# Score operands stacked on 96 partitions, and the head mix of two units in one step, in a four-layer graph kernel

## The chip, the cores and the metric

The kernel runs on all 8 cores of one Trainium2 chip. The metric is the device time of the slowest core in microseconds (us). Every core runs the same program on four of the 32 graphs; nothing is exchanged between cores.

## What is computed

`x` is 32 graphs of 256 nodes with 256 features; `adj` is one 256 x 256 adjacency matrix for all. Four layers run one after another, each on the normalised and clipped input, each added to its input:

```python
for layer in (L0, L1, L2, L3):
    h = jnp.maximum(_layernorm(x, axis=-1), 0.0)
    x = x + layer(h, adj, ...)
```

L0 is graph attention with one head, L1 graph attention with four heads, an output head and a feed-forward part, L2 a message sum over neighbours. L3, the layer that is changed, is masked attention with 8 heads of 32 features:

```python
q = split_heads(h @ Wq.T + bq); k = split_heads(h @ Wk.T + bk); v = split_heads(h @ Wv.T + bv)
scores = jnp.einsum('bhqd,bhkd->bhqk', q, k) / sqrt(32)
attn = softmax(where(adj == 0, -inf, scores))
out = einsum('bhqk,bhkd->bhqd', attn, v) ... @ Wo.T + bo
```

## The kernel before

Each core holds its four graphs in four slots. A slot has its own SBUF tiles and two PSUM banks, bankA and bankB, and goes through some 130 steps. A step (a name and a number) belongs to one engine: P (TensorE), D (VectorE), A (ScalarE) or G (GpSimd, called POOL in the profile). Steps of the four slots are mixed, so that one slot works while another waits.

The order is made by a planner at build time. `pass_steps` (L124) lists each step's predecessors, `STEPS` and `LONG_STEPS` (L51) their assumed costs in ns, `HOP` the time from one engine to another, `ARRIVE` when loads are assumed to land. `interleave` (L316) is a list scheduler over them; among the steps that are ready it takes the one with the highest rank, which is the chain behind it plus the weights in `URGENT`, `FAVOUR` and `SET_FAVOUR`. Each engine's program is that order, walked by `walk` (L484). It is fixed: an engine executes its steps in it and waits, by semaphore, where one is not ready.

Precision comes from splitting a float32 operand into a rounded high part (type fp32r, which TensorE runs in one pass) and the rest: a product is high x high + high x low + low x high, hence the threefold matmuls in `three` (L1145) and in the score. Matmuls on plain float32 appear as two records each in the trace.

In L3 a *unit* h is two heads of one tile of 128 query rows. Per slot there are 8 units:

- `q`, `k`, `v` (TensorE, helper line L1145) make the projections; `qs` and `qlo` (ScalarE L790, VectorE L1064) split q into QH and QL, `ks` and `klo` (VectorE, L1058 and L1072) split k into KH and KL. These are four quarters of one tile, QK. The 32 features of head `pair * 2 + o` lie on partitions 32 * pair to 32 * pair + 31.
- `score` (L1332): for each of the two heads three matmuls with 32 contraction rows, into a half of bankB each.
- `smax` (VectorE L1083): scale, mask and row maximum; `sprob` (ScalarE L739): exponential and row sum.
- `spturn` (TensorE L1230): four transposes of the 128 x 512 probabilities, again into bankB; `spvals` (ScalarE L748): copy to PT.
- `smix` (L1350): for each of two key tiles and two heads a float32 matmul of PT with VV, into bankA, 32 output partitions each.

Score and turned probabilities share bankB, so in a slot score h+1 waits for smax h, turn h for smax h+1, and score h+2 for spvals h. Behind the 8 units come `rinv`, `oturn` (L1360), `oT`, `onorm` (L1092), `wo` (L1370), `done` (L1098) and the store, which SP (SyncE) issues on L577. SP's queue carries all loads at the start and the four stores.

## Time and profile before

| | us |
|---|---|
| median of 2 runs (281.9, 287.42) | 284.66 |
| the profiled execution | 281.99 |
| its span, first to last instruction | 280.2 |
| TensorE (PE) busy in the span | 246.5 (88%) |
| VectorE (DVE) busy | 200.9 (72%) |
| ScalarE (ACT) busy | 185.2 (66%) |
| GpSimd (POOL) busy | 86.6 (31%) |

The profile is one execution on the slowest core. The spans of the eight cores are 275.4 to 280.2 us, the mean granted TensorE clock is 0.988 to 0.994 of 2.4 GHz. Busy time is a union of intervals. Matmuls are pipelined and their ends are modelled, so for the cost of a group of matmuls the distance from its start to the next group's start is used below. A line number can be that of a helper. The DMA engines move 9.18 MB on SP's queue, nearly all in the first 40 us.

### The profile page before, as it was taken

Reading aid. Unit: us, or ns where it says so; the run is one execution under the profiler, and the core shown is the slowest. Engines: PE = TensorE matmul, PEld = TensorE weight load, DVE = VectorE, ACT = ScalarE, POOL = GpSimd, SP = SyncE. Lnnn points to the kernel's source line nnn. Section 1 sums busy time; section 2 is a strip of 40 time slices with the busy share of each in tenths; the row PEclk is TensorE's granted clock in tenths of the full one; section 3 lists DMA queues with packets and bytes.
Section 4 is the critical chain, followed back from the end, with each engine's and each line's share of the span. In section 5 each row is a group of like instructions: output and inputs, shape, how many; then the busy total and the mean of one; then the engine's idle time right before and its main releaser. Section 6 shows DMA issues by size and latency. Waiting matters only on the chain.

```text
span 280.2 us, 5321 instructions; the slowest of 8 cores (275.4 to 280.2 us)
## 1 busy us (share of the span) xinstructions
PE 246.5 (88%) x1729; PEld 211.8 (76%) x1729; DVE 200.9 (72%) x684; ACT 185.2 (66%) x484; POOL 86.6 (31%) x160
## 2 busy tenths in 40 slices
PE   0078787699999769999999979999989999999984
PEld 0068575588887659998899958998877997988763
DVE  2377999979999999997575495869577765455342
ACT  1257994637889877869643662376767767989850
POOL 3041179102043324040865474575332300000000
PEclk9999999799999999999999997999999999999999
DMA  6799640000000000000000000000000000010012
GB/s 132 172 265 327 119 150 0 1 4 0 0 4 0 0 0 4 1 2 0 0 2 0 1 0 2 1 0 2 1 4 0 2 0 2 2 40 2 0 40 75
DMA packets 8247, 9.52 MB, mean 34 GB/s; under 512 B 536, under 2 KB 7708, under 8 KB 8092
## 3 DMA queue, kind: packets, MB, share of 16 engines
q1 hardware_dynamic: 8220, 9.18, 12.2%
q8 instruction: 14, 0.23, 0.3%
q14 instruction: 13, 0.11, 0.1%
HBM read 8.13 MB, written 1.05 MB: 33 GB/s over the span
## 4 chain that ended last, share of the span: by engine, by line
PE 47%; DVE 18%; issue 14%; ACT 8%; POOL 5%; DVEq 4%; POOLq 3%; ACTq 0%
PE bankA L1145 8%; PE bankB L1332 7%; PE bankB L1145 6%; PE bankB L1230 6%; PE bankA L1350 4%; DVE LG L944 4%; DVE LG L935 3%; PE bankB L1370 3%; PE bankB L1243 2%; POOLq L614 2%; ACT HN L696 2%; DVE EL L814 2%; PE bankA L1265 2%; ACT PR L727 2%; PE bankA L1293 2%
## 5 line engine op out<-in xcount | busy, mean ns | idle before, releaser
L748 ACT ACTIVATE PT<-bankB 128x512 f32<-128x512 f32 x48 | 26.9, 598 | 13.2 <-PE bankB L1230 13.2
L646 POOL TENSOR_TENSOR QK<-EL,ER 128x256 fp32r<-128x256 f32 x24 | 19.6, 838 | 43.5 <-ACT ER L769 43.5
L1230 PE MATMUL bankB<-ident,PR 128*128 128x128 f32 x192 | 27.9, 281 | 3.9 <-ACT PR L727 1.9
L727 ACT ACTIVATE PR<-LG,NMX 128x256 f32<-128x256 f32 x48 | 24.0, 506 | 6.3 <-DVE NMX L944 6.3
L1230 PEld LDWEIGHTS bankB<-ident,PR 128*128 128x128 f32 x192 | 21.4, 142 | 7.8 <-ACT PR L727 2.4
L944 DVE CUSTOM_DVE_ANT_0 LG<-LG,LK 128x256 f32<-128x256 f32 x48 | 23.5, 531 | 1.0 <-ACT LK L719 0.8
L1332 PE MATMUL bankB<-QK 32*128 32x256 f32 x192 | 24.1, 293 | 0.1
L1332 PEld LDWEIGHTS bankB<-QK 32*128 32x128 f32 x192 | 20.0, 184 | 4.2 <-issue 3.5
L610 POOL TENSOR_TENSOR NM<-zero,MV 128x2 f32<-128x2 f32 x20 | 4.5, 227 | 56.0 <-DVE MV L904 56.0
L696 ACT ACTIVATE HN<-X,NMR,RS 128x256 f32<-128x256 f32 x32 | 17.5, 595 | 5.5 <-POOL NMR L615 5.5
L1083 DVE CUSTOM_DVE_ANT_0 LK<-bankB,mask 128x256 f32<-128x256 f32 x32 | 12.0, 421 | 10.7 <-PE bankB L1332 10.4
L719 ACT ACTIVATE LK<-LG 128x512 f32<-128x512 f32 x24 | 15.0, 631 | 6.2 <-DVE LG L935 6.1
L1083 DVE CUSTOM_DVE_ANT_0 LG<-bankB,mask 128x256 f32<-128x256 f32 x32 | 12.1, 421 | 9.3 <-PE bankB L1332 9.0
L1246 PE MATMUL bankA<-VAL,PT 128*128 128x256 f32 x64 | 15.3, 385 | 1.8 <-ACT PT L748 1.8
L1243 PE MATMUL bankA<-PT,VAL 128*128 128x256 f32 x64 | 15.1, 382 | 1.8 <-DVE LG L935 1.6
L739 ACT ACTIVATE PR<-LK,SMX 128x256 f32<-128x256 f32 x32 | 15.9, 510 | 0.0
L739 ACT ACTIVATE PR<-LG,SMX 128x256 f32<-128x256 f32 x32 | 15.9, 510 | 0.0
L1350 PE MATMUL bankA<-PT,ET 128*32 128x128 f32 x256 | 15.0, 278 | 1.0 <-ACT PT L748 1.0
L1243 PE MATMUL bankB<-PT,VAL 128*128 128x256 f32 x64 | 15.1, 379 | 0.0
L901 DVE BATCH_NORM_STATS2 ST<-X 128x6 f32<-128x256 f32 x32 | 12.0, 416 | 4.2 <-DMA X<-in_x 3.4
L613 POOL TENSOR_TENSOR RS<-VE,minus_half 128x2 f32<-128x2 f32 x20 | 13.9, 696 | 2.9
L1246 PEld LDWEIGHTS bankA<-VAL,PT 128*128 128x128 f32 x64 | 11.7, 190 | 4.1 <-ACT PT L748 2.5
(225 smaller groups left out, 762.1 us busy)
## 6 DMA issues: line engine op xcount, KB each, us to landing
X<-in_x SPq DMA_DIRECT2D x4, 256.0 KB, 9.3
ET<-in_L_gnn_W_heads SPq DMA_DIRECT2D x4, 256.0 KB, 7.8
ET<-in_L_gnn_a_heads SPq DMA_DIRECT2D x1, 1024.0 KB, 10.0
ET<-in_L_gnn_W_out SPq DMA_DIRECT2D x1, 1024.0 KB, 12.9
out_dram<-ET SPq DMA_DIRECT2D x4, 256.0 KB, 2.2
VAL<-in_L_gnn_W SPq DMA_DIRECT2D x1, 512.0 KB, 9.0
LK<-in_adj SPq DMA_DIRECT2D x1, 256.0 KB, 4.6
VAL<-in_L_gnn_W SPq DMA_DIRECT2D x1, 256.0 KB, 4.8
```

Source lines behind the costliest of these rows:

```text
L696: ins = act.activation(HN[s][:, t, :], src[s][:, t, :], f, bias=NMR[s][:, t:t + 1], scale=RS[s][:, t:t + 1])
L727: ins = act.activation(PR[s][:, t, :], LG[s][:, t, :], ACT.Exp, bias=NMX[s][:, t:t + 1], scale=-1.0, accum_out=SUM[g % 2][s][:, t:t + 1])
L739: ins = act.activation(PR[s][:, o, :], SG[h % 2][s][:, o, :], ACT.Exp, bias=SMX[h % 2][s][:, o:o + 1], scale=-1.0, accum_out=SUM3[s][:, t, ...
L748: act.activation(PT[s][:, :, :], two(bank), ACT.Copy).then_inc(pvals_up[s], 1)
L944: ins = dve.tensor_tensor_reduce(out=LG[s][:, t, :], in0=LG[s][:, t, :], in1=LK[s][:, t, :], scale=-SLOPE[g], scalar=3.0e38, op0=ALU.add, ...
L1083: ins = dve.tensor_tensor_reduce(out=SG[h % 2][s][:, o, :], in0=bankB[s][:, o * N:(o + 1) * N], in1=mask[:, h % T, :], scale=-SCALE, scala ...
L1145: last = pe.matmul(bank, stat(a, k), mov(b, k), start=(n == 0), stop=(n == len(ops) - 1))
L1230: last = pe.transpose(bank[:, j * N + t * P:j * N + (t + 1) * P], PR[s][:, t, j * P:(j + 1) * P], ident[:, :])
L1243: last = pe.matmul(gm_bank(s, g)[:, t * N:(t + 1) * N], VAL[s][:, j, c:c + P], PT[s][:, j, :], start=(j == 0), stop=(j == T - 1))
L1246: last = pe.matmul(bankA[s][:, t * D:(t + 1) * D], PT[s][:, j, t * P:(t + 1) * P], VAL[s][:, j, 0:D], start=(j == 0), stop=(j == T - 1))
L1332: last = pe.matmul(bankB[s][:, o * N:(o + 1) * N], a[s][r:r + DH, o, t * P:(t + 1) * P], b[s][r:r + DH, o, :], start=(n == 0), stop=(n == 2))
L1350: last = pe.matmul(bankA[s][r:r + DH, c:c + P], VV[s][:, j, d:d + DH], PT[s][:, j, o * P:(o + 1) * P], start=(j == 0), stop=(j == T - 1), ...
```

## The change

**Score.** Behind the split of q and k, 24 DMAs per slot, issued by SP in four new steps `put` 0 to 3 of six each, copy 64 KB each from SBUF to SBUF: for every head QH, QH and QL are stacked on 96 partitions of QS, and KH, KL and KH on 96 partitions of KS. The sum of the three products is then one contraction over 96 rows, and a unit has two matmuls instead of six. Puts 0 and 1 carry heads 0 to 3 (semaphore `first_in`), puts 2 and 3 heads 4 to 7 (`second_in`).

**Mix.** The units are numbered differently (`unit`), so that units 2n and 2n+1 are two pairs of heads of the same row tile. Their turned probabilities go to PT and PT2, and one `smix` does both: eight matmuls that go round four groups of 32 output columns.

**Buffers.** QS lies where QK was, KS on ER, VV on HN, RIB on X. HH shares its address with PR3 (the probabilities of L3), KL with X, QH with PT2, KH with PR; QL is new. So klo waits for POOL's bias sum (X free), the first sprob for v (HH free), and the second spvals for all 24 DMAs (QH free). The columns of Wq and Wk are paired in another way. The build asks for a smaller DMA scratch.

**Order.** All assumed costs, hops, arrivals and weights of the planner are new; SP becomes its fifth engine, and two terms are added: `beside` (with `BESIDE = 0` it has no effect) and `SHARED`/`LOUD`, by which some VectorE steps take longer while certain GpSimd steps run. So the order of all engines changes.

```diff
-         "vs": ("A", 478), "score": ("P", 646), "smax": ("D", 686), "sprob": ("A", 986), "spturn": ("P", 434),
-         "spvals": ("A", 478), "smix": ("P", 479), "onorm": ("D", 620), "oturn": ("P", 434), "oT": ("A", 478),
+         "vs": ("A", 478, 588), "score": ("P", 270, 400), "smax": ("D", 691, 777), "sprob": ("A", 985, 1088),
+         "spturn": ("P", 440, 601), "spvals": ("A", 478, 597), "smix": ("P", 580, 700), "onorm": ("D", 600, 692),
+         "put": ("S", 2700, 4700)}
...
-ARRIVE = {"adjf": 4050, "split0": 4780, "dots0": 5510, "bob": 8180, "split1": 16300, "dots1": 19220, "split5": 22860,
+ARRIVE = {"adjf": 3900, "split0": 11800, "dots0": 11800, "bob": 15000, "split1": 26900, "dots1": 29300, "split5": 34300,
...
+BESIDE = 0
+TOGETHER = 2613721
+LOUD = ("elo", "gb", "gain", "lo1", "lo5")
+SHARED = {"logit": 0.45, "pnorm": 0.45, "elast": 0.5, "elu": 0.15, "dots5": 0.6, "dots1": 0.6}
...
+    add(("put", 0), ("qlo", 0))
+    add(("put", 1), ("klo", 0), ("put", 0))
+    add(("put", 2), ("put", 1))
+    add(("put", 3), ("put", 2))
     for h in range(H3):
-        add(("score", h), ("smax", h - 1) if h else ("klo", 0), ("spvals", h - 2) if h > 1 else None)
+        add(("score", h), ("smax", h - 1) if h else ("put", 1), ("put", 3) if h == H3 // 2 else None, ("spvals", h - 2) if h > 1 else None)
...
+def unit(h):
+
+    return PAIR * (h // (PAIR * T)) + h % PAIR, h // PAIR % T
...
+        HH, PR3 = at_one_address("HH", "PR3", [K, N])
+        KL, X = at_one_address("KL", "X", [T, D])
...
+        QH, PT2 = at_one_address("QH", "PT2", [T, N])
+        QL = per_slot("QL", [T, N], f32r)
...
+        KH, PR = at_one_address("KH", "PR", [T, N])
...
+                def put(s, n):
+
+                    heads_in = (first_in, second_in)[n // 2]
+                    if n == 0:
+                        sp.wait_ge(taken[s], T_QUERY)
+                    if n == 1:
+                        sp.wait_ge(taken[s], T_KEY)
+                    stack, parts = ((QS, (QH, QH, QL)), (KS, (KH, KL, KH)))[n in (1, 2)]
+                    for i in (2 * (n // 2), 2 * (n // 2) + 1):
+                        heads = slice(2 * PAIR * (n // 2) + i % 2, 2 * PAIR * (n // 2) + i % 2 + PAIR + 1, PAIR)
+                        for b, part in enumerate(parts):
+                            sp.dma_start(stack[s][b * DH:(b + 1) * DH, heads, :].bitcast(f32),
+                                         part[s][i * DH:(i + 1) * DH, :, :].bitcast(f32)).then_inc(heads_in[s], 16)
...
+                    if h == 0:
+                        act.wait_ge(product[s], V)
...
+                    if r == GATS + 1:
+                        act.wait_ge(second_in[s], 16 * PUTS)
+                    side = PT2 if r > GATS and (r - GATS) % 2 else PT
...
                 def klo(s, _):
 
+                    dve.wait_ge(xb_up[s], 3)
...
                     if h == 0:
-                        pe.wait_ge(taken[s], T_KEY)
+                        pe.wait_ge(first_in[s], 16 * PUTS)
...
+                    if h == H3 // 2:
+                        pe.wait_ge(second_in[s], 16 * PUTS)
...
                     for o in range(PAIR):
-                        for n, (a, b) in enumerate(((QH, KH), (QH, KL), (QL, KH))):
-                            last = pe.matmul(bankB[s][:, o * N:(o + 1) * N], a[s][r:r + DH, o, t * P:(t + 1) * P],
-                                             b[s][r:r + DH, o, :], start=(n == 0), stop=(n == 2))
+                        head = pair * PAIR + o
+                        last = pe.matmul(bankB[s][:, o * N:(o + 1) * N], QS[s][0:STACK, head, t * P:(t + 1) * P],
+                                         KS[s][0:STACK, head, :], start=True, stop=True)
...
                 def smix(s, h):
 
-                    pe.wait_ge(pvals_up[s], GATS + h + 1)
+                    pe.wait_ge(pvals_up[s], GATS + 2 * h + 2)
...
                     for j in range(T):
-                        for o in range(PAIR):
-                            d = (pair * PAIR + o) * DH
-                            r, c = d % P, d // P * N + t * P
-                            last = pe.matmul(bankA[s][r:r + DH, c:c + P], VV[s][:, j, d:d + DH], PT[s][:, j, o * P:(o + 1) * P],
+                        for n in range(2 * PAIR):
+                            d = (h // T * 2 * PAIR + n) * DH
+                            r, o = n * DH, n % PAIR
+                            last = pe.matmul(bankA[s][r:r + DH, c:c + P], VV[s][:, j, d:d + DH],
+                                             (PT, PT2)[n // PAIR][s][:, j, o * P:(o + 1) * P],
                                              start=(j == 0), stop=(j == T - 1), tile_position=(0, r))
```

## Rows read from the trace of the kernel before

**Rows 1.** Busy time by stretch, profiled core: PE, PEld, DVE, ACT, POOL; clock; DMA.
```profile
0.00:30.00 30.00, 14.12 (x85) 12.21 (x86) 16.09 (x55) 14.61 (x35) 6.44 (x24) 1.00 0.87 221
30.00:110.00 80.00, 69.92 (x374) 58.20 (x374) 74.56 (x266) 60.77 (x147) 27.10 (x38) 0.98 0.07 20
110.00:187.00 77.00, 74.64 (x474) 67.84 (x473) 56.74 (x165) 44.95 (x112) 38.32 (x67) 0.98 0.00 1
187.00:240.00 53.00, 52.10 (x444) 44.31 (x445) 36.33 (x131) 36.96 (x106) 14.70 (x32) 1.00 0.01 2
240.00:268.00 28.00, 28.00 (x299) 23.35 (x299) 13.04 (x63) 24.21 (x81) 0.00 (x0) 1.00 0.03 11
268.00:280.20 12.20, 7.71 (x61) 5.92 (x59) 4.14 (x7) 3.74 (x9) 0.00 (x0) 1.00 0.19 66
```

**Rows 2.** The same view of ScalarE's fullest ten us.
```profile
250.00:260.00 10.00, 10.00 (x109) 8.39 (x108) 4.30 (x22) 9.70 (x33) 0.00 (x0) 1.00 0.01 2
```

**Rows 3.** Groups by line: busy us, mean ns, idle before.
```profile
L1332 PE MATMUL bankB<-QK 32*128 32x256 f32 x192 | 24.1, 293 | 0.1
...
L944 DVE CUSTOM_DVE_ANT_0 LG<-LG,LK 128x256 f32<-128x256 f32 x48 | 23.5, 531 | 1.0 <-ACT LK L719 0.8 <-issue 0.2
...
L1350 PE MATMUL bankA<-PT,ET 128*32 128x128 f32 x256 | 15.0, 278 | 1.0 <-ACT PT L748 1.0
...
L1083 DVE CUSTOM_DVE_ANT_0 LG<-bankB,mask 128x256 f32<-128x256 f32 x32 | 12.1, 421 | 9.3 <-PE bankB L1332 9.0 <-issue 0.3
```

**Rows 4.** TensorE timeline, one unit: start us, duration, engine, line, operation.
```profile
186.56 0.28 PE L1145 MATMUL bankA<-wvl,HH 128*128 128x256 f32 x1
186.68 0.28 PE L1145 MATMUL bankA<-wvh,HL 128*128 128x256 f32 x1
186.89 0.97 PE L1332 MATMUL bankB<-QK 32*128 32x256 f32 x6
187.79 0.66 PE L1156 MATMUL bankB<-ident,HN 128*128 128x128 f32 x4
```

**Rows 5.** TensorE timeline, two and three units side by side.
```profile
210.50 1.32 PE L1332 MATMUL bankB<-QK 32*128 32x256 f32 x12
211.75 0.66 PE L1350 MATMUL bankA<-PT,ET 128*32 128x128 f32 x16
212.34 0.66 PE L1156 MATMUL bankB<-ident,HN 128*128 128x128 f32 x4
...
240.02 1.92 PE L1332 MATMUL bankB<-QK 32*128 32x256 f32 x18
241.88 1.07 PE L1350 MATMUL bankA<-PT,ET 128*32 128x128 f32 x24
242.88 1.29 PE L1230 MATMUL bankB<-ident,PR 128*128 128x128 f32 x9
```

**Rows 6.** Busy time of L739 alone, then of L748, from 187 us.
```profile
187.00:280.20 93.20, 33.53 (x128) 1.00 0.04 13
...
187.00:280.20 93.20, 17.76 (x32) 1.00 0.04 13
```

**Rows 7.** SP timeline: start us and duration of an issue.
```profile
0.72 0.43 SPq L540 DMA_DIRECT2D X<-in_x  x1
1.21 0.46 SPq L545 DMA_DIRECT2D LK<-in_adj  x1
```

**Rows 8.** What SP waited for: us, times, longest.
```profile
SPq L577 <- DVE ET L1098: 241.2, 4, 211.9
```

**Rows 9.** DMA issues: KB each, median us from issue to landing.
```profile
out_dram<-ET SPq DMA_DIRECT2D x4, 256.0 KB, 2.2
...
LK<-in_adj SPq DMA_DIRECT2D x1, 256.0 KB, 4.6
```

**Rows 10.** VectorE timeline: qlo, then klo.
```profile
193.97 0.85 DVE L1064 SCALAR_TENSOR_TENSOR QK<-bankA,bcol,QK 128x256 fp32r<-128x256 f32 x2
...
195.67 0.88 DVE L1072 SCALAR_TENSOR_TENSOR QK<-bankB,bcol,QK 128x256 fp32r<-128x256 f32 x2
```

More of the change, by code:

```diff
@@ new lines @@
+SHARED = {"logit": 0.45, "pnorm": 0.45, "elast": 0.5, "elu": 0.15, "dots5": 0.6, "dots1": 0.6}
+FAVOUR = (5645093, 6081673, 3563746, 5749398)
+URGENT = {"relu": 50254293, "elast": 44707145, "gain": 41983432, "eT": 41567139, "put": 39770847,
+          "qlo": 38306847, "ehi": 36717249, "lo": 36527874, "pnorm": 29006643, "coef": 27907519,
+          "expo": 27642417, "eturn": 27435315, "sdp": 26888871, "x1": 26486897, "pvals": 26262470,
+          "pturn": 26240652, "ks": 26028603, "x0": 18534135, "down": 15938108, "score": 15822980,
+          "smix": 14000570, "elu": 13762104, "spturn": 13749664, "self": 13701604, "x2": 13429879,
+          "qs": 12796334, "leak": 12258763, "elo": 12251181, "edge": 11615651, "k": 9836638,
+          "v": 9742241, "prob": 9718286, "nbr": 9348277, "oT": 4880948, "msg": 4591130, "wo": 3642238,
+          "q": 2815237, "vals": 2343750, "stats": 1883754, "onorm": 1335855, "sd": -1330991,
+          "spvals": -2812865, "rinv": -3951037, "done": -4814325, "mix": -5292489, "sprob": -6741872,
+          "norm": -6947369, "dst": -7664103, "mhi": -8490026, "proj": -9857081, "klo": -10487512,
+          "gb": -15689609, "mlo": -16622035, "smax": -16648289, "up": -20133170, "ysum": -21173187,
+          "turn": -22055339, "hi": -28116117, "oturn": -28922217, "logit": -43178605, "vs": -48020375}
@@ L313, in arrives, with beside, share @@
     return ARRIVE.get(name, 0)
+def beside(a, b):
+    if a is None or a[0] == b[0] or a[1][0] != b[1][0]:
+        return 0
+    pairs = a[1][1] // T, b[1][1] // T
+    apart = pairs[0] != pairs[1] if a[1][0] == "score" else a[1][0] == "smix" and pairs[0] % 2 != pairs[1] % 2
+    return BESIDE if apart else 0
+def share(step):
+    return SHARED.get(step[0], 0)
 def interleave(after):
@@ L339, in interleave @@
     for _ in after:
-        start, e = min((max(free[e], min(able[e].values())), e) for e in "PDAG" if able[e])
+        start, e = min((max(free[e], min(able[e].values())), e) for e in "PDAGS" if able[e])
         x = max((y for y in able[e] if able[e][y] <= start), key=rank)
+        start = max(able[e][x], free[e] - beside(last[e], x))
         del able[e][x]
-        free[e] = start + times(x[1])[0] + ISSUE[e]
+        last[e] = x
+        busy = times(x[1])[0]
+        late[x] = share(x[1]) * max(0, min(loud - start, busy / (1 - share(x[1]))))
+        if x[1][0] in LOUD or busy > 2000 and e == "G":
+            loud = start + busy
+        free[e] = start + busy + late[x] + ISSUE[e]
         began[x] = start
@@ L577, in store @@
                     sp.dma_start(rows(out, s), XO[s]).then_inc(stored[s], 16)
-                walk({"done": store})
+                walk({"put": put, "done": store})
                 for s in range(SLOTS):
```

108 lines of the change are left out of this document (51 added, 57 removed), and 22 rows, old and new, of the table STEPS.

## The prediction

> **What bounds the kernel now.** I read the busy time by stretch first [rows 1]; it ends at 280.2 us, the span of the profiled core. That execution took 281.99 us, so 1.8 us lie around the span. The two timed runs are 281.9 and 287.42 us with a median of 284.66; the profiled execution agrees with the lower one, and my sum is made against 281.99 us. About 2% is what a measurement of this kernel can tell from no change.
>
> TensorE's part differs by stretch. From 0 to 30 us the inputs arrive and it works 14.1 us. From 30 to 110 us VectorE is the fuller engine (74.6 of 80 us, TensorE 69.9). From 110 to 268 us TensorE hardly rests: 74.6 of 77, 52.1 of 53, 28.0 of 28. The last 12.2 us are an ending chain. The six stretches add up to 246.5 us of TensorE. The attention layer (the score, mask, exponential, turn and mix steps of L3) starts at 187 us and fills the rest. There a second engine comes close: ScalarE does 24.2 of 28 us, and in its fullest 10 us 9.70 [rows 2].
>
> So a microsecond taken from TensorE between 187 and 240 us is worth a microsecond, as ScalarE has 16 us of room (37.0 of 53). One taken between 240 and 268 us is worth less, because ScalarE then sets the pace.
>
> **Score: six short matmuls become two.** A unit (two heads of one row tile) issues six 32-row matmuls now. The timeline gives the pitch, from one group's start to the next one's: 187.79 - 186.89 = 0.90 us for one unit alone and 211.75 - 210.50 = 1.25 us for two units of different slots side by side; three together take 241.88 - 240.02 = 1.86 us at most and 1.60 at least, mean 1.72 [rows 4, 5]. There are 12 groups of one unit (10.8 us), 4 of two (5.0) and 4 of three (6.9): 22.7 us for 32 units, against a busy time of 24.1, in which overlapping ends are modelled [rows 3].
>
> No row shows a 96-row matmul. The nearest are the 128-row ones of 256 columns, with starts 0.12 us apart [rows 4]. Two of them make 0.24 us a unit, the low bound. The high bound adds what a 32-row group pays beyond 6 x 0.12: 0.90 - 0.72 = 0.18 us, so 0.42. I take 0.24, as 96 rows are nearer to 128 than to 32: 32 x 0.24 = 7.7 us, a saving of 15.0 (9.3 at the other bound).
>
> The Trainium skill bears on that 0.18 us: TensorEngine Tiling (Array Packing), Key Properties, says that changing the tiling mode drains the engine. 96 rows fit only its untiled 128-row mode, so by the page no drain is left around the scores, 7.7 us; were the drain kept it would be 13.4 us. The row at 186.68, 0.21 us ahead of the score group where 0.12 is usual [rows 4], agrees.
>
> **Mix: four column groups instead of two.** By the same pitches the 32 units take 14.4 us now (busy 15.0 [rows 3]), 0.45 each. Two units whose heads lie in different column groups, side by side, took 212.34 - 211.75 = 0.59 us [rows 5]; this is the pattern of the new step, eight matmuls over four column groups. The high bound is two thirds of three units' 1.00 us (242.88 - 241.88), 0.67; the low one 0.45, if eight cost what four do. I take 0.59, the row of the same pattern: 16 x 0.59 = 9.4 us, a saving of 5.0 (3.7 to 7.2). TensorE thus loses 20.0 us of 246.5. The turns are untouched.
>
> **Where this lands.** From 187 to 240 us there are 18 units of score in 12.9 us and 12 of mix in 5.1; new 4.3 and 3.5: **-10.2 us**, all on the path. From 240 to 268 us 14 and 17 units take 9.8 and 6.9; new 3.4 and 5.0, so TensorE needs 19.7 of 28 us. But ScalarE's exponentials and copies cost (33.5 + 17.8) / 32 = 1.60 us a unit by busy time [rows 6], and its 24.2 us at the 97% of its best stretch take 25.0 us: **-3.0 us**, not -8.3.
>
> **The DMAs.** Each slot gets 24 transfers of 64 KB on SP's queue, which waits only for the four stores after the loads, 241.2 us in all [rows 8]. An issue costs 0.50 us (starts 0.72, 1.21 [rows 7]); the low bound is what the first one itself lasted, 0.43 us. No row shows an SBUF-to-SBUF transfer; landing is bounded by 2.2 us (the store, on an idle queue) and 4.6 (the second load [rows 9]); the queue is idle, so I take 2.2. The first put may go when qlo is done (194.82), the second when klo is done (196.55) [rows 10]. SP is then issuing until 194.82 + 6.0 = 200.8, and the first score may start at 203.0, 6.5 us after klo instead of at once; with the low issue cost it is 5.6, with a landing of 4.6 it is 8.9. The second twelve land 6 us later, at 209.0. Behind them wait score 4 and, less obviously, the second spvals on ScalarE, because PT2 lies on QH. From the first score to that copy lie two rounds of score, mask, exponential and turn, some 4 to 5 us, so ScalarE may stand for 1 to 2 us a slot, with every other slot's copies queued behind it. What hides the 6.5 us is the other slots' work (52.1 of 53 us). The last slot has the least of it. I take **+2 us** in all, bounds 0 and +26 (4 x 6.5, no cover). The new waits of klo (for the bias sum on POOL) and of the first sprob (for v) are for things finished some us earlier: nothing while POOL has 38 us idle in 187 to 240 as now. The moved buffers, the other pairing of the weights' columns and the smaller DMA scratch add no instruction: nothing.
>
> **The refitted order.** Every engine's order is recomputed with other costs, so all steps move. Within attention, units can move from the last 28 us, full on ScalarE, to the 53 us before. From 187 us on TensorE would have 87.8 - 20.0 = 67.8 us of work and ScalarE 64.9 (37.0 + 24.2 + 3.7). TensorE's at 95% with 4.5 us of ending chain is 75.9 us, against the 93.2 - 13.2 = 80.0 already counted: up to -4. In the first 110 us VectorE has 5.4 us idle after 30 us, and the reduction of L944 takes 531 ns a time where the same form on L1083 takes 421 [rows 3]: 48 x 0.11 = 5.3 us, lost where POOL works too (the new planner has a term for it). Up to -10.7, and the loss from a worse order may be as big as the gain. I take **-4** for attention, as both engines leave that room, and **-4** for the start, less than half.
>
> **Sum.** 280.2 - 10.2 - 3.0 + 2 - 4 - 4 = 261.0 us of span, plus 1.8: 262.8, say **263 us**. Its own range is 255 to 272.
>
> **Rivals.**
> *The order finds all the room.* TensorE's work is 226.5 us and its idle time, 33.7 now, falls to 24 by the 8 to 10 us at the start: 250.5 + 1.8 = 252 us. For it: TensorE idles 15.9 of the first 30 us, where the order in the code expected W0 (its dots0) at 5.5 us. Against: VectorE stays at 93% from 30 to 110 us. Chance 0.20.
> *ScalarE and the chain take it back.* Only -10.2 remains, and +2 for the waits: 280.2 - 8.2 + 1.8 = 274 us. For it: 9.70 of 10 us [rows 2]. Against: ScalarE's 16 us of room before 240. Chance 0.15. The Trainium skill speaks of this against the change: the same page, PSUM Bottleneck, says that tiling speeds up TensorE but not the emptying of PSUM, which may become the bottleneck. Applied to all of attention it gives this rival's 274 us; the trace agrees for the last 28 us alone.
> *The 96-row matmul keeps its drain.* 5.7 us of the saving go, at most: 268 us. Chance 0.05.
> *TensorE waits in its order for the puts* (the other side). The queue is strict: a score placed ahead of its data holds every slot's work. Exposed at all four slots it costs 26 us and only the 20 us of TensorE work are gained: 281.99 + 6 = 288 us. It is slower than no change from 5 us a slot, and by 2% from 6.4. For it: the wait is new and long. Against: it needs no cover at any slot, where TensorE has other slots' work in 98% of the stretch. Chance 0.06.
> The forecast itself has 0.54.
>
> The range reaches from the best order to the third case: 250 to 276 us, with 0.08 left out below and 0.11 above. Faster by over 2% (below 279 us, 276 with the ordinary doubt of the 274 us case): 0.87. Within 2%: 0.07. Slower: 0.06.
>
> **What would show it.** L1332's successor: 64 matmuls, starts 0.12 apart, each unit 0.24. Mix groups 0.56 to 0.62 us, 16 of them. ScalarE above 90% in the last 30 us with TensorE below. SP's issues 0.4 to 0.5 us apart and 12 of them ahead of the first score. TensorE busy near 226 us, idle 33 to 38. Wrong would be: TensorE's waits named DMA adding to over 8 us, issues over 0.6 us, or a span over 274 us with TensorE's work reduced as said.

## The result, and the profile after

The changed kernel takes **286.23 us** (median of 43 runs, 283.24 to 298.5) where the kernel before takes 284.87 (42 runs). The ratio is 1.0059, with a 95% interval of 1.0038 to 1.0081: no gain, rather half a per cent of loss. The forecast was 263 us, its range 250 to 276. Medians are of all executions; ratios leave out those in which one die of the chip ran at a lower granted clock and longer.

The profiled execution took 286.79 us, its span is 285.0. Busy time by stretch, in the columns of [rows 1]:

```profile
0.00:30.00 30.00, 13.49 (x82) 12.77 (x83) 14.88 (x53) 13.26 (x31) 5.44 (x22) 1.00 0.88 215
30.00:110.00 80.00, 72.11 (x388) 58.84 (x387) 73.02 (x267) 60.74 (x146) 26.31 (x39) 0.98 0.10 23
110.00:187.00 77.00, 73.92 (x465) 66.34 (x464) 58.99 (x172) 47.10 (x116) 41.77 (x71) 1.00 0.01 4
187.00:240.00 53.00, 43.88 (x366) 37.46 (x364) 33.12 (x121) 37.62 (x108) 13.11 (x29) 0.94 0.39 93
240.00:268.00 28.00, 21.85 (x194) 16.78 (x194) 12.42 (x55) 18.80 (x62) 0.00 (x0) 0.88 0.22 56
268.00:285.00 17.00, 10.70 (x112) 7.94 (x112) 6.37 (x21) 8.38 (x24) 0.00 (x0) 1.00 0.14 47
```

Up to 187 us TensorE has done 159.5 us of work, before it was 158.7: the start, for which the forecast gave 4 us, gave 0.8. From 187 us on it has 76.4 us of work in 98.0 us, where it had 87.8 in 93.2. So 11.4 us of work are gone and 16.2 us of idle time have come (21.6 against 5.4), which is the 4.8 us by which the span is longer. ScalarE did not fill up either: 18.8 of 28 us where it had 24.2 [rows 1]. The granted clock has fallen as well, to 0.94 and 0.88 where it was 1.00.

Who takes the place of TensorE stands in the page's chain that ended last (shares of the span, by engine):

```profile
PE 25%; DVE 22%; SPq 18%; ACT 10%; issue 10%; DVEq 6%; DMA 5%; POOL 2%; POOLq 1%; ACTq 0%
```

SyncE's queue carries 18% of the chain; by line 16% is L634, the transfer of `put`, and 2% the loads at the start. Its timeline at the beginning, start and duration of issues (x2: two of them in one row), and at the end:

```profile
183.77 1.38 SPq L634 DMA_DIRECT2D QK<-QH  x2
185.19 0.60 SPq L634 DMA_DIRECT2D QK<-QL  x1
185.83 1.24 SPq L634 DMA_DIRECT2D QK<-QH  x2
187.11 0.60 SPq L634 DMA_DIRECT2D QK<-QL  x1
...
251.74 0.60 SPq L634 DMA_DIRECT2D QK<-QL  x1
```

Three issues take from 185.19 to 187.11, so one starts every 0.64 us. The 96 of them need 61.4 us, one after another, and they run from 183.8 to 252.3, with 7 us of pauses in those 68.6. The order was laid out for 2.70 us per six, 0.45 each (the entry of `put` in the diff). The landing time is short and no trouble:

```profile
ER<-KH SPq DMA_DIRECT2D x32, 64.0 KB, 2.0
```

What is late because of it, in the timelines of TensorE (scores at 208.94 and 241.13, behind idle times in brackets) and of ScalarE (the second copy of a slot, which waits for all 24 transfers), and a stretch of TensorE behind the first stall:

```profile
208.94 1.22 PE L1402 MATMUL bankB<-ER,QK 96*128 96x256 f32 x4 [2.10 <-DMA ER<-KH]
...
211.70 0.41 PE L1362 MATMUL bankA<-HH,adjT 128*128 128x256 f32 x1
211.91 0.41 PE L1362 MATMUL bankA<-HL,adjT 128*128 128x256 f32 x1
...
241.13 0.51 PE L1402 MATMUL bankB<-ER,QK 96*128 96x256 f32 x2 [3.48 <-DMA ER<-KH]
...
254.63 0.48 PE L1402 MATMUL bankB<-ER,QK 96*128 96x256 f32 x2 [2.29 <-ACT PT L816]
```

```profile
245.21 0.60 ACT L816 ACTIVATE PT<-bankB 128x512 f32<-128x512 f32 x1 [5.95 <-DMA QK<-QL]
...
253.88 1.08 ACT L816 ACTIVATE PT<-bankB 128x512 f32<-128x512 f32 x2 [1.72 <-DMA QK<-QL]
```

The two direct waits of TensorE are 5.6 us and ScalarE's are 7.7; the wait at 254.63 is ScalarE's own stall handed on. Behind the stall at 208.94 matmuls of 256 columns start 0.21 us apart, where [rows 4] have 0.12: TensorE runs at the lower of its two clock levels for a while (0.77 granted from 210 to 220 us). Taken half a microsecond at a time, the granted clock is 0.50 from about 207.7 to 214.5 us, from 241.9 to 245.3 and from 255.5 to 258.9. The first fall comes within the idle time of 2.10 us (one of 1.14 lies just ahead of it), the others shortly behind the idle times of 3.48 and 2.29. So each of the three stalls comes with some microseconds of half clock besides the idle time.

The mix is as costed, the score is not quite. The kernel of a later experiment has the same operations and few waits; its TensorE timeline (L1413 is the score, L1308 the turn, L1431 the mix), at full clock:

```profile
220.77 0.40 PE L1413 MATMUL bankB<-BOTH 96*128 96x256 f32 x2
221.01 0.60 PE L1308 MATMUL bankB<-ident,PR 128*128 128x128 f32 x4
...
237.89 0.48 PE L1413 MATMUL bankB<-BOTH 96*128 96x256 f32 x2
238.21 0.60 PE L1308 MATMUL bankB<-ident,PR 128*128 128x128 f32 x4
238.75 0.64 PE L1431 MATMUL bankA<-PT,HN 128*32 128x128 f32 x16
239.32 0.50 PE L1413 MATMUL bankB<-BOTH 96*128 96x256 f32 x2
...
258.22 0.48 PE L1413 MATMUL bankB<-BOTH 96*128 96x256 f32 x2
258.64 0.65 PE L1431 MATMUL bankA<-PT,HN 128*32 128x128 f32 x16
```

A mix step of sixteen records (eight matmuls, two units) takes 0.57 us to the next start. A unit's two 96-row matmuls take 0.24, 0.32 and 0.42 us here. Of the 32 units in this trace, 20 stand alone and are followed before their own modelled end: six take 0.24 us (all behind matmuls of a projection or of the message sum), eight 0.31 to 0.34, and six 0.40 to 0.42 (five of them ahead of a mix). Their mean is 0.32 us, where the forecast has 0.24.

### The profile page after: what moved, and what is told of

Its sections match the earlier page's. It is cut to its first block, busy times and chain, and to the rows that moved or that the text cites. A ratio compares the mean times of both kernels' runs of the same rounds, so it can differ in the third digit from the quotient of the medians.

```text
span 285.0 us, 5169 instructions; the slowest of 8 cores (276.8 to 285.0 us)
## 1 busy us (share of the span) xinstructions
PE 235.9 (83%) x1601; PEld 200.1 (70%) x1601; DVE 198.8 (70%) x684; ACT 185.9 (65%) x484; POOL 86.6 (30%) x160
## 3 DMA queue, kind: packets, MB, share of 16 engines
q1 hardware_dynamic: 15892, 15.48, 22.2%
## 4 chain that ended last, share of the span: by engine, by line
PE 25%; DVE 22%; SPq 18%; ACT 10%; issue 10%; DVEq 6%; DMA 5%; POOL 2%; POOLq 1%; ACTq 0%
SPq L634 16%; PE bankA L1214 4%; PE bankB L1299 4%; DMA bob<-in_L_gnn_bo 3%; PE bankB L1214 3%; DVE LG L1003 3%; DVE EL L882 3%; DVE LG L1012 2%; ACT PT L816 2%; ACT PR L790 2%; PE bankB L1441 2%; PE bankA L1334 2%; SPq L594 2%; PE bankB L1402 2%; DVE PR L1049 2%
## 5 line engine op out<-in xcount | busy, mean ns | idle before, releaser
L816 ACT ACTIVATE PT<-bankB 128x512 f32<-128x512 f32 x48 | 28.1, 593 | 17.3 <-PE bankB L1299 9.1
L1299 PE MATMUL bankB<-ident,PR 128*128 128x128 f32 x192 | 30.4, 285 | 9.3 <-DVE SMX L1152 3.9
L1299 PEld LDWEIGHTS bankB<-ident,PR 128*128 128x128 f32 x192 | 21.8, 143 | 15.6 <-issue 8.5
L709 POOL TENSOR_TENSOR QK<-EL,ER 128x256 fp32r<-128x256 f32 x24 | 19.4, 829 | 39.8 <-ACT ER L837 39.8
L790 ACT ACTIVATE PR<-LG,NMX 128x256 f32<-128x256 f32 x48 | 23.9, 505 | 2.5 <-DVE NMX L1012 2.5
L1402 PE MATMUL bankB<-ER,QK 96*128 96x256 f32 x64 | 16.1, 342 | 9.2 <-DMA ER<-KH 5.6
L1152 DVE CUSTOM_DVE_ANT_0 LG<-bankB,mask 128x256 f32<-128x256 f32 x32 | 12.3, 421 | 14.6 <-PE bankB L1402 13.9
L1012 DVE CUSTOM_DVE_ANT_0 LG<-LG,LK 128x256 f32<-128x256 f32 x48 | 20.9, 481 | 1.8 <-ACT LK L782 1.5
L1152 DVE CUSTOM_DVE_ANT_0 LK<-bankB,mask 128x256 f32<-128x256 f32 x32 | 12.3, 421 | 13.7 <-PE bankB L1402 11.5
L1402 PEld LDWEIGHTS bankB<-ER,QK 96*128 96x128 f32 x64 | 11.0, 214 | 11.6 <-DMA ER<-KH 6.1
L1315 PE MATMUL bankA<-VAL,PT 128*128 128x256 f32 x64 | 16.8, 410 | 1.6 <-ACT PT L816 1.5
L1315 PEld LDWEIGHTS bankA<-VAL,PT 128*128 128x128 f32 x64 | 12.4, 201 | 4.1 <-ACT PT L816 2.3
L1003 DVE SCALAR_TENSOR_TENSOR LG<-bankA,SD,mask 128x256 f32<-128x256 f32 x32 | 13.8, 476 | 1.8 <-PE bankA L1285 1.4
```

The lines of the kernel that those rows point to most:

```text
L790: ins = act.activation(PR[s][:, t, :], LG[s][:, t, :], ACT.Exp, bias=NMX[s][:, t:t + 1], scale=-1.0, accum_out=SUM[g % 2][s][:, t:t + 1])
L816: act.activation(side[s][:, :, :], two(bank), ACT.Copy).then_inc(pvals_up[s], 1)
L1003: ins = dve.scalar_tensor_tensor(LG[s][:, t, :], dst_bank(s, g)[:, 0:N], SD[s][:, t, h:h + 1], mask[:, t, :], ALU.add, ALU.add)
L1012: ins = dve.tensor_tensor_reduce(out=LG[s][:, t, :], in0=LG[s][:, t, :], in1=LK[s][:, t, :], scale=-SLOPE[g], scalar=3.0e38, op0=ALU.add, ...
L1152: ins = dve.tensor_tensor_reduce(out=SG[h % 2][s][:, o, :], in0=bankB[s][:, o * N:(o + 1) * N], in1=mask[:, unit(h)[1], :], scale=-SCALE, ...
L1299: last = pe.transpose(bank[:, j * N + t * P:j * N + (t + 1) * P], (PR if r < GATS else PR3)[s][:, t, j * P:(j + 1) * P], ident[:, :])
```

## The experiments

**1. Is it the issues, or the bytes?** Three kernels in the changed kernel's own order, step for step. The first moves the same bytes in a third of the issues. It leaves out the stacking of high and low parts (it copies 96 rows as they lie), so its scores are of other data.

```diff
-                        for b, part in enumerate(parts):
-                            sp.dma_start(stack[s][b * DH:(b + 1) * DH, heads, :].bitcast(f32),
-                                         part[s][i * DH:(i + 1) * DH, :, :].bitcast(f32)).then_inc(heads_in[s], 16)
+                        sp.dma_start(stack[s][0:3 * DH, heads, :].bitcast(f32),
+                                     parts[0][s][0:3 * DH, :, :].bitcast(f32)).then_inc(heads_in[s], 16)
```

> Puts with the same bytes in a third of the transfers: one transfer of 96 partitions (192 KB) in place of three of 32 (64 KB), 32 issues in place of 96. It leaves out the stacking of the high and low parts: all 96 rows are copied from the first 96 rows of QH or KH, so the scores are of other data; the matmuls keep their shapes. Theory A (SyncE's queue bounds the attention stretch: 96 issues of 0.64 us one after another are 61 us, where the order was laid out for 43): the queue needs 20 to 25 us, TensorE's waits on the transfers (11.7 us in the changed kernel) go, and the time falls to 262 to 272 us. Theory B (bytes or contention of the transfers: 6 MB more moved in SBUF, landing late, VectorE and ScalarE slowed): nothing changes, 285 to 288 us. Theory C (the transfers are not late, the refitted order and ScalarE bound the end): 283 to 288 us.

Measured: 275.3 us, ratio to before 0.9655 (0.9591 to 0.9719). The 11.7 us of waits in that text add the rows of weight loads and of matmuls, which tell of the same stalls; it is 5.6 us. The second cuts each transfer in two:

```diff
+                            for c in (slice(0, N // 2), slice(N // 2, N)):
+                                sp.dma_start(stack[s][b * DH:(b + 1) * DH, heads, c].bitcast(f32),
+                                             part[s][i * DH:(i + 1) * DH, :, c].bitcast(f32)).then_inc(heads_in[s], 16)
```

> The same computation and the same bytes with each transfer cut into two of half the columns: 192 issues of 32 KB in place of 96 of 64 KB. Theory A: the queue needs 192 x 0.64 = 123 us from 184 us on, so the last half of the heads can begin only at about 307 us and the time is 320 to 345 us. Theory B (bytes): 285 to 290 us, since the bytes are the same. Theory C: 283 to 290 us.

Measured: 346.9 us, ratio 1.2175 (1.2049 to 1.2301). SyncE's timeline (four issues of 32 KB from 205.91 to 208.43, so 0.63 each at half the bytes) and the score's line in the page's groups:

```profile
205.91 2.48 SPq L635 DMA_DIRECT2D QK<-QH  x4
...
208.43 1.21 SPq L635 DMA_DIRECT2D QK<-QL  x2
```

```profile
L1403 PE MATMUL bankB<-ER,QK 96*128 96x256 f32 x64 | 18.1, 381 | 54.8 <-DMA ER<-KH 42.8
```

In the kernel with 32 issues of 192 KB SyncE's timeline has

```profile
225.01 2.54 SPq L633 DMA_DIRECT2D ER<-KH  x4
```

so an issue costs 0.63 to 0.64 us with 32, 64 or 192 KB in it. Theory A predicted 320 to 345 us for twice the issues, 2 us short of the measured time, and theory B at most 290. Bytes and contention are out. The time of the first kernel is, however, 3 us above theory A's bound: issues alone do not explain all of the miss.

A layout in which one transfer takes two row groups of one operand gave no result. The third kernel is the whole computation with half the issues. The stacks of q and k are laid side by side in SBUF (head by head: QS, QS, KS, KS), and their four sources too, so that one transfer of 128 KB takes q's and k's rows of a row group:

```diff
+                    for i in (2 * g, 2 * g + 1):
+                        for b, w in enumerate((slice(0, 3, 2), slice(0, 4, 3), slice(1, 3))):
+                            sp.dma_start(BOTH[s][b * DH:(b + 1) * DH, 4 * i:4 * i + 4, :].bitcast(f32),
+                                         four[i * DH:(i + 1) * DH, w, :, :].bitcast(f32)).then_inc(heads_in[s], 16)
```

> The whole computation of the changed kernel with its own order kept step for step, and half the issues at the same bytes: Q's and K's rows of one row group go in one transfer of 128 KB (48 issues on SyncE, all behind klo), which the stacks and their sources laid side by side in SBUF make possible. Theory A (the issues, 0.64 us each whatever they carry, are what takes the gain): 48 x 0.64 = 31 us of queue, the transfer waits of TensorE go from 11.7 us to 2 or less, and the time is 272 to 278 us, near the 275.3 of the run with 32 fat transfers, and under the kernel before. Rival B (bytes): 285 to 288 us. Rival E (the run with 32 fat transfers was fast because its copied data let the clock or the engines run otherwise, not because of the issues): 283 us or more. If waiting for klo with Q's rows too costs as much as the issues save: 281 to 285 us.

Measured: **274.68 us, ratio to before 0.9648 (0.9597 to 0.9698)**: 3.5% faster than the kernel before and 11.6 us faster than the changed one. Its transfers, and its stretches from 187 us on:

```profile
BOTH<-FOUR SPq DMA_DIRECT2D x48, 128.0 KB, 2.4
```

```profile
187.00:240.00 53.00, 47.68 (x409) 40.77 (x407) 36.61 (x137) 41.47 (x123) 12.39 (x28) 0.97 0.56 124
240.00:268.00 28.00, 22.56 (x255) 17.14 (x254) 13.57 (x55) 22.68 (x71) 0.00 (x0) 1.00 0.04 14
...
187.00:272.60 85.60, 71.33 (x665) 58.52 (x663) 51.03 (x193) 64.15 (x193) 12.39 (x28) 0.98 0.38 87
```

TensorE no longer waits for a transfer anywhere in attention, and its clock is back at 0.97 and 1.00. Of the 12.4 us that the span loses (285.0 to 272.6), 5.1 are TensorE's busy time (76.4 to 71.3 us) and 7.3 are idle time (21.6 to 14.3). Of the 5.1, 1.3 were done before 187 us (160.8 us against 159.5); the rest are the same matmuls, with a clock of 0.98 in place of 0.93.

**2. Other ways round the queue.** K's 48 transfers on GpSimd, first with an order laid out anew for it, then with the changed kernel's own order:

```diff
+                def kput(s, n):
+                    if n == 1:
+                        pool.wait_ge(taken[s], T_KEY)
...
+                            pool.dma_start(stack[s][b * DH:(b + 1) * DH, heads, :].bitcast(f32),
+                                           part[s][i * DH:(i + 1) * DH, :, :].bitcast(f32))
```

> The same computation and the same 96 transfers, Q's 48 issued by SyncE and K's 48 by GpSimd, which is busy for 13 of the 53 us from 187 to 240. Theory A (it is one queue's issue rate): SyncE needs 31 us, and if GpSimd issues one in 0.6 to 1.0 us, the time is 268 to 277 us. If GpSimd needs over 1.3 us an issue, its 48 take over 62 us and nothing is won: 285 to 300 us, with ScalarE's waits on GpSimd's NMR longer. Rival B (contention of the transfers): 285 to 288 us whatever the issue time.

> The changed kernel with its own order kept step for step, and K's 48 transfers issued by GpSimd in their places in that order (Q's 48 stay on SyncE). The earlier run with two queues had a new order as well; in it GpSimd's issues stood 0.53 us apart and landed 2.2 us later. Theory A (one queue's 61 us is what takes the gain): SyncE needs 31 us and GpSimd 25, about what the run with 32 fat transfers had, so 270 to 277 us. Rival (GpSimd's issues push back its NMR and bias steps, for which ScalarE waits): 279 to 286 us. Rival B (contention of the transfers): 285 to 288 us.

Measured: 305.4 us (ratio 1.0777, 1.0656 to 1.0898) with the new order, 286.9 us (1.0082, 1.0048 to 1.0116) with the old one. GpSimd issues faster than SyncE (0.53 us a start), and no transfer is late any more. But GpSimd has work of its own. Its timeline in the first of the two kernels, and the second one's stretch and ScalarE's first wait:

```profile
196.33 1.06 POOL L728 DMA_DIRECT2D ER<-KH  x2
197.38 0.54 POOL L728 DMA_DIRECT2D ER<-KL  x1
```

```profile
187.00:240.00 53.00, 40.99 (x338) 34.90 (x335) 32.02 (x118) 34.13 (x99) 38.06 (x76) 0.94 0.42 103
```

```profile
ACT HN L774 <- POOL NMR L680: 31.5, 14, 5.5
```

GpSimd is busy for 38.1 of 53 us instead of 13.1, and ScalarE waits 31.5 us for its NMR, against 18.3 in the changed kernel (from 180 us on 13.7 against 3.7). The queue is relieved and the normalisation is late instead. That is the named rival. The Trainium skill (DMA: Bandwidth & Descriptors, Issuing engines are not separate DMA queues) says that issuing from several engines saves only the issuing time, "which is usually small relative to the DMA itself". Here one issue is 0.64 us against 2.0 to the landing, and 96 of them are 61.4 us on one engine; the trace does not agree that it is small.

Half the puts (heads 4 to 7 stacked by 48 transfers, heads 0 to 3 with the old six matmuls):

```diff
+                        if pair < 2:
+                            for n, (a, b) in enumerate(((QH, KH), (QH, KL), (QL, KH))):
```

> The same computation with half the puts: heads 4 to 7 are stacked (48 transfers of 64 KB), heads 0 to 3 keep the six matmuls of 32 rows straight from QH, QL, KH, KL and wait for no transfer; mix as in the changed kernel. Theory A (the queue is what takes the gain): 48 x 0.64 = 31 us of queue lie beside the first half of the heads, TensorE's and ScalarE's waits on transfers go, TensorE does 32 x 0.5 = 16 us less half of that gained: 270 to 277 us. If the order and ScalarE set the end whatever the queue does: 279 to 286 us.

Measured: 291.6 us, ratio 1.0311 (1.0165 to 1.0458). No score waits for a transfer, yet it is slower. This one has a new order too, and leads to the next question.

**3. What is the order worth?** The planner with the one entry put right, then the planner's tables and weights over the old scores and mix, then over the old scores with the new mix:

```diff
-          "put": ("S", 2700, 4700)}
+          "put": ("S", 3840, 5900)}
```

> The changed kernel with one entry of the planner's table put right: a group of six transfers is counted with 3.84 us (6 x 0.64) in place of 2.70, so the order of all engines is laid out anew. The 96 issues stay. Theory A with a fixed queue cost: an order that knows the queue can win back only what the surprise cost; the planner's own arithmetic says 5.5 us less than the present order under true costs: 279 to 284 us, and the queue's 61 us stay as the floor. Rival D (only the wrong entry was the trouble, the queue itself would be hidden): 265 to 272 us. Rival C (the order does not matter or gets worse): 285 to 290 us.

> The order alone: the kernel before, with the planner, its weights and its tables of the changed kernel (score and mix steps at their old costs). If the refitted order is worth what the forecast gave it (4 us and up to 4 at the start): 276 to 281 us. If the order is neutral: 283 to 286 us. If the new weights fit only the new costs: 286 to 292 us.

> The mix part alone: the head mix of two units in one four-column-group step, the scores as before (six matmuls of 32 rows a unit, no puts), the order laid out by the changed planner for these costs. The forecast's term for the mix is 5.0 us of TensorE in the attention stretch, half of it on the path, and 4 us for the refitted order: 276 to 281 us if both hold. If only the mix's own saving is real: 281 to 283 us. Rival (the refitted order is worse than the old one, as the run with the corrected put cost, 295 us, hints): 285 to 292 us.

Measured: 295.3 us (ratio 1.0361, 1.0283 to 1.0440), 294.0 us (1.0405, 1.0274 to 1.0536) and 296.6 us (1.0475, 1.0272 to 1.0677). None of the five orders that the new planner laid anew comes near the kernel before: these three, the half of the puts (291.6) and the new order with two queues (305.4). For three of them the same steps were measured in another order too, so that the order alone is to blame: the corrected table (295.3 against 286.2), the two queues (305.4 against 286.9) and the old steps (294.0 against 284.9). The half of the puts has no such twin, and its cause stays open. The new mix with the old scores came out no worse than the same steps in the changed kernel's own order (296.6 against 304.9, below). The first of the three differs from the changed kernel by one truer number and is 9 us slower. Its stretch from 268 us on, and that of the order alone:

```profile
268.00:310.00 42.00, 15.62 (x108) 10.87 (x100) 5.56 (x18) 6.81 (x19) 0.00 (x0) 0.76 0.04 13
```

```profile
268.00:310.00 42.00, 22.16 (x146) 16.01 (x144) 7.32 (x26) 11.61 (x34) 0.00 (x0) 0.87 0.04 13
```

TensorE has 15.6 and 22.2 us of work left at 268 us, the kernel before 7.7 [rows 1], and the granted clock is down. That the weights are fitted to one cost table is likely and not shown. But a part of the change can't be priced by a kernel whose order is laid out anew. From here on every kernel keeps an order as it stands. The reverse, the stacked scores in the order of before (puts right behind qlo and klo, old mix):

```diff
+            if y[1] == ("qlo", 0):
+                order.append((y[0], ("put", 0)))
+            if y[1] == ("klo", 0):
+                order += [(y[0], ("put", n)) for n in (1, 2, 3)]
```

> The score part alone in the order of the kernel before: scores stacked by 96 transfers of SyncE, placed right behind qlo and klo, the mix as before, every other step where it was. TensorE has 15 us less work. The old order puts a slot's first score at its klo, so nothing covers the 12 issues and the landing. Theory A: the queue's 61 us from about 188 us on end near 250 us, and the scores of the last slots hold all slots' work behind them on TensorE: 290 to 310 us. If the forecast's sum without the refit were right (saving 13, waits 2): 271 to 276 us.

Measured: 307.5 us, ratio 1.0792 (1.0749 to 1.0835). TensorE's largest wait:

```profile
PE bankB L1367 <- DMA ER<-KH: 23.9, 4, 6.5
```

Four slots, 6.5 us at the longest, 23.9 in all: nearly the forecast's upper bound of 26 us for the DMAs. The waits cost more than their length, though. The forecast priced this case at 288 us; it is 307.5. One thing that came with them is the clock:

```profile
187.00:240.00 53.00, 37.41 (x250) 31.40 (x249) 27.83 (x96) 26.91 (x73) 15.60 (x34) 0.84 0.27 67
240.00:268.00 28.00, 18.07 (x136) 14.99 (x136) 9.02 (x37) 11.77 (x36) 0.00 (x0) 0.76 0.42 101
```

In the changed kernel's order TensorE's waits for transfers are 5.6 us.

**4. What is each part worth in one and the same order?** The score part undone (no transfers, six matmuls a unit):

```diff
-                        last = pe.matmul(bankB[s][:, o * N:(o + 1) * N], QS[s][0:STACK, head, t * P:(t + 1) * P],
-                                         KS[s][0:STACK, head, :], start=True, stop=True)
+                        for n, (a, b) in enumerate(((QH, KH), (QH, KL), (QL, KH))):
+                            last = pe.matmul(bankB[s][:, o * N:(o + 1) * N], a[s][r:r + DH, o, t * P:(t + 1) * P],
+                                             b[s][r:r + DH, o, :], start=(n == 0), stop=(n == 2))
```

> The changed kernel with its own order kept step for step, and the score part undone: no transfers, six matmuls of 32 rows a unit from QH, QL, KH, KL, the first score waiting for klo alone; the new mix stays. TensorE has 15 us more work, SyncE 61 us less. If the stacking's saving and its queue cancel as theory A has it (13 us gained, 11 to 13 lost): 284 to 289 us. If the transfers cost more than they gain: under 283 us. If the stacking is still worth much in spite of the queue: 291 us or more.

> The score part undone in the changed kernel's own order once more (no transfers, six matmuls of 32 rows a unit), since its times lay between 300.8 and 318.3 us and give no ratio. Against the merged transfers (274.7 us) TensorE has 15 us more work. If a microsecond of score is seen as in the run with doubled scores (5.2 of 7.7 us, 0.68): 15 x 0.68 = 10 us more, 285 us. If all of it is seen: 290 us. Over 295 us: the six-matmul scores cost more than their own length in this order.

Measured: 300.8 to 318.3 us the first time, which gives no ratio, and 304.9 us the second, ratio 1.0659 (1.0520 to 1.0798). Its cores differ by the clock that they were granted, so one number would mislead. Core 7 and then core 4 of one execution:

```profile
187.00:240.00 53.00, 50.95 (x429) 42.69 (x429) 31.85 (x118) 35.15 (x104) 9.59 (x22) 1.00 0.01 2
240.00:268.00 28.00, 25.49 (x234) 19.84 (x235) 11.87 (x52) 19.15 (x62) 0.00 (x0) 0.94 0.03 11
268.00:287.10 19.10, 12.40 (x124) 9.16 (x122) 6.46 (x20) 8.46 (x24) 0.00 (x0) 1.00 0.12 42
```

```profile
240.00:268.00 28.00, 27.09 (x194) 20.51 (x193) 9.48 (x44) 16.63 (x53) 0.00 (x0) 0.68 0.03 11
268.00:306.10 38.10, 31.76 (x198) 23.33 (x198) 10.00 (x34) 13.88 (x40) 0.00 (x0) 0.63 0.06 22
```

Core 7, near full clock, ends at 287.1 us; core 4, for 66 us at 0.68 and 0.63, ends at 306.1. The like of it is core 7 of the merged kernel, in the same order:

```profile
187.00:270.10 83.10, 69.42 (x660) 56.90 (x660) 50.49 (x190) 63.61 (x192) 11.23 (x25) 1.00 0.38 87
```

It ends at 270.1 us, so in this order the stacked score is worth 17.0 us near full clock, with 19.4 us less of TensorE's work (88.8 to 69.4). That is more than the 15.0 forecast, because nearly all units stand alone here, where six matmuls cost 0.90 us [rows 4]; in the kernel before 20 of the 32 stand in twos and threes [rows 5]. The rest of the 30 us between the medians (304.9 and 274.7) goes with the clock; why the clock fell so far on some cores stays open.

The mix part undone, in the changed kernel and in the merged one:

```diff
-                    for j in range(T):
-                        for n in range(2 * PAIR):
+                    for u, j in ((0, 0), (0, 1), (1, 0), (1, 1)):
+                        for n in range(u * PAIR, u * PAIR + PAIR):
```

> The changed kernel with its own order kept step for step, and the mix part undone: each step still mixes two units, but one after the other, with two column groups at a time as before. TensorE has 5 us more work. Theory A: TensorE stands 9 us a pass for scores whose transfers are late, so most of the 5 us falls into time it had idle: 286 to 289 us. By the forecast (half of it on the path): 289 to 291 us.

> The kernel with merged transfers and the mix part undone (two column groups at a time, 5 us more of TensorE), which prices the new mix where no transfer is late. By the forecast some 2.5 us of it are on the path: 277 us. Theory F: 275 to 277 us. If TensorE sets the pace: 279 to 280 us.

Measured: 287.8 us (ratio 1.0117, 1.0056 to 1.0178) against 286.2, and 275.7 us (0.9673, 0.9633 to 0.9712) against 274.7. The medians differ by 1.5 and 1.0 us and the intervals overlap in both pairs: the new mix is worth some 1 us, with or without the queue, and it is not told from nothing.

**5. What holds the other 12 us?** In the merged kernel, one engine's work at a time. 16 copies moved from ScalarE to VectorE; 16 more copies on ScalarE; each score done twice:

```diff
+                    if h % 2:
+                        dve.wait_ge(pturned[s], GATS + h + 1)
...
+                        dve.tensor_copy(PT2[s][:, :, :], two(bankB[s])).then_inc(pvals_up[s], 1)
...
+                    if r > GATS and (r - GATS) % 2:
+                        act.activation(SPARE[s][:, :, :], two(bank), ACT.Copy)
...
-                    for o in range(PAIR):
+                    for o in (0, 1, 0, 1):
```

> The kernel with merged transfers (274.7 us), its order kept, and the copy of every second turned unit (16 copies of 0.59 us, those into PT2) made by VectorE instead of ScalarE, in its place in the order. From 227 to 247 us ScalarE was busy 19.7 of 20 us and VectorE 11.8. Theory F (what is left beside the queue is ScalarE's pace in the last 45 us): ScalarE loses 9.5 us, some 5 of them where it is full, and the time is 268 to 271 us. Theory G (no engine's rate but the chain of each slot from klo to its output, and the order): VectorE's masks come later by the copies, 274 to 279 us.

> The kernel with merged transfers and 16 more copies of 0.59 us on ScalarE, each ahead of a copy into PT2 and written where nobody reads (9.5 us of added work). Theory F: most of it is seen, 6 to 9 us more, 281 to 284 us. Theory G (ScalarE has room, 21 us of the last 85 idle): 1 to 4 us more, 276 to 279 us.

> The kernel with merged transfers and each unit's two score matmuls done twice (64 more matmuls, 7.7 us more of TensorE at a pitch of 0.12 us). Theory F: TensorE has 12 us of room from 187 us on, so 1 to 3 us more, 276 to 278 us. If TensorE still sets the pace, or if each score lies on the chain of its slot: 6 to 8 us more, 281 to 283 us.

Measured: 281.4 us (ratio 0.9849, 0.9784 to 0.9915), 280.8 us (0.9856, 0.9806 to 0.9906), 279.9 us (0.9818, 0.9772 to 0.9864). From 187 us to the end, in that order:

```profile
187.00:281.10 94.10, 76.75 (x675) 62.90 (x674) 62.15 (x211) 57.50 (x177) 13.38 (x31) 0.92 0.35 80
```

```profile
187.00:279.50 92.50, 74.77 (x672) 60.54 (x671) 52.03 (x195) 71.19 (x209) 13.09 (x29) 0.96 0.36 81
```

```profile
187.00:278.90 91.90, 78.95 (x739) 67.19 (x738) 52.26 (x195) 64.44 (x193) 13.38 (x31) 0.97 0.35 81
```

ScalarE's added work is 7.0 us (71.19 - 64.15), and 6.1 are seen. TensorE's is 7.6 (78.95 - 71.33), and 5.2 are seen, though both engines had 14 and 21 us idle. Taking 6.7 us from ScalarE and giving VectorE 11.1, where it had 34 us idle, costs 6.7 us. A part of each figure is clock, which differs from core to core (0.92, 0.96 and 0.97 in the rows above, 0.98 in the merged kernel). Among the cores whose mean granted clock is 0.985 or more, the median span is 270.0 us in the merged kernel and 273.6, 274.2 and 275.5 in the three: 3.6 us for the moved copies, 4.2 of 7.0 for ScalarE's added work, 5.5 of 7.6 for TensorE's. So neither theory F nor the claim that there is room holds. No engine's total is the bound. A score, a mask, an exponential, a turn and a copy follow one another in each slot, and every engine runs them in a fixed order. A microsecond put on ScalarE or TensorE is seen for the larger part. Whether the slots' chains or the fixed order hold it, these runs do not separate. The chain that ended last in the merged kernel hops between engines (start, duration, what):

```profile
242.62 0.25 PE bankB L1413 x2
243.08 0.42 DVE LG L1161
243.51 0.34 DVE LG L1161
244.00 0.63 PE bankB L1308 x4
...
261.01 1.09 ACT PR L813 x4
```

What was not tried is an order laid for the merged transfers.

## Why the prediction was wrong

**The result.** 263 us forecast, 286.2 measured, outside the range. Two steps failed, of nearly equal size: the price of the DMAs, 11.6 us (286.2 to 274.7), and what attention was to gain, most of the other 11.9 (274.7 to 262.8). Of the stated signs, TensorE's waits for DMA stayed under 8 us (5.6); the issues over 0.6 us and the span over 274 us (285.0) came, with TensorE's work at 235.9 us where about 226 was forecast.

**The DMAs: the first step that failed.** "I take +2 us in all, bounds 0 and +26". The issue was taken as 0.50 us from [rows 7] and is 0.64; the landing was taken as 2.2 and is 2.0. The size of the issue is the smaller fault. The larger one is that I asked only how late one slot's first twelve transfers come (6.5 us, and 6.5 is what the old order shows). I never added up the queue: 96 issues are 48 us even at 0.50, in an attention stretch of 93, and four slots share it. With 0.64 they are 61.4 us, and the slots' halves queue behind one another. ScalarE, to which the forecast gave 1 to 2 us of waiting a slot, waits 7.7 in all. The upper bound was no bound either: with the waits in full the time is 307.5 us, where +26 gave 288.

**What hides it.** "Other slots' work (52.1 of 53 us)" was the cover. With the old order the full 23.9 us showed; TensorE's being busy was no cover there.

**Score: the term was mis-sized.** "I take 0.24" holds for six of the 20 units; their mean is 0.32, so 10.4 us in place of 7.7, and the saving against the 22.7 us is 12.3 for 15.0. The matmuls themselves are 0.12 us apart, as forecast: done twice, a unit ahead of a mix takes 0.65 us (250.21 to 250.86 in that run) where one takes 0.41. What was left out is the time beside them, which depends on the neighbours: 0.24 us was read between projections. The rival in which the 96-row matmul keeps its drain (a unit at 0.42) has six of the 20 on its side, and the sentence that no drain is left around the scores is not borne out.

**Mix: right in size, wrong in worth.** 0.57 to 0.58 us a step for 0.59. The forecast let 3.5 of the 5.0 us land (5.1 to 3.5 us before 240, 6.9 to 5.0 behind); some 1 us landed, within the noise.

**Where this lands, and the refitted order: the second step that failed.** The merged kernel is free of the queue and ends at 272.6 us of span instead of 261.0. The start gave 2.1 us (160.8 us of TensorE work by 187 us, before 158.7) of the 4 forecast. The forecast then had 67.8 us of TensorE work in 78.0 us (261.0 less the 183 left at the start); counted from the same work done, the merged kernel has 73.4 in 87.7. So 1.9 us are the start, 5.6 are more work and 4.1 more idle time. Of the 5.6, 2.7 are the score's term above; the rest is not taken apart. For the idle time, "TensorE's at 95% with 4.5 us of ending chain" took the engines' totals as the bound. Work added to either engine showed for the larger part while both had idle time, so the totals are not the bound; the slots' chains in their fixed orders fit what was seen.

**The rivals.** The merged kernel's 274.7 us is the number of "ScalarE and the chain take it back" (274, 0.15). That the number agrees is in part luck: the rival's sum has no gain at the start and +2 us for waits that are gone. Its chain half fits, its ScalarE half does not: with ScalarE relieved of 6.7 us the time rose. The Trainium skill's rule behind it (TensorEngine Tiling (Array Packing), PSUM Bottleneck) is that emptying PSUM may become the bottleneck once TensorE is fast. The added copies (6.1 of 7.0 us seen) do not speak against it; but TensorE's added work was seen as well (5.2 of 7.6), and handing copies to the freer engine did not help.
"TensorE waits in its order for the puts" (288, 0.06) was the right mechanism, and its number is luck: exposed in full it costs 307.5 us, not 288. It was given so little because it was made to need all four slots exposed in full; in fact 5.6 us of direct waits, ScalarE's 7.7 and the lower clock that came with them go with a loss of 11.6 us.

## What to carry to other kernels

Before moving work into DMAs, multiply the number of issues by the time of one and lay the product beside the stretch in which they must run; here 0.64 us an issue did not depend on the bytes, so fewer and larger transfers were the remedy (layouts side by side, so that one transfer serves two operands). Read the cost of a short group of matmuls beside the neighbours that it will have; here 0.24 us between projections became 0.42 between a turn and a mix. Where the order is written out by a planner with fitted weights, price an edit by keeping the order and changing one thing; here an order laid out anew for one corrected cost lost 9 us by itself. Where several chains run in fixed orders, do not value a saving by the busiest engine's total: add a known amount of work to one engine and see how much of it shows.

## What the runs showed of the hardware

- An issue on SyncE's queue takes 0.63 to 0.64 us for SBUF-to-SBUF transfers of 32, 64 or 192 KB, start to start, 0.50 for the first loads [rows 7]. On GpSimd the 64 KB transfer's issue takes 0.53 us.
- Such a transfer lands 1.9 us (32 KB), 2.0 (64 KB), 2.4 (128 KB) or 3.2 us (192 KB) after its issue.
- Two 96-row matmuls of 256 columns took 0.24 us to the next group's start behind a projection, 0.31 to 0.34 in eight other places (behind a turn, most of them) and 0.40 to 0.42 in six, five of them ahead of a mix.
- TensorE's granted clock was at half for 3.4 to 6.8 us during or behind each of three stalls of 2.1 to 3.5 us. With six-matmul scores it averaged 0.68 and 0.63 for 66 us on one core and 0.94 to 1.00 on another of the same execution, 306.1 against 287.1 us.
